# A graph kernel's row pass and support stage: loops of 64 and 32 turns against turns written out

## The chip, the cores and the metric

The kernel runs on one core of a Trainium2 chip. A core has five engines with an instruction stream each: TensorE (PE, matrix products; PEld is its weight load), VectorE (DVE), ScalarE (ACT), GpSimd (POOL) and SyncE (SP, which here only issues transfers). The engines run apart and wait for each other through semaphores. Transfers between the chip's memory (HBM) and the on-chip memory run on 16 DMA engines; SP issues most, POOL issues the indirect ones, whose rows are picked by a list of indices. The metric is the time on the device in microseconds (us), from the first to the last instruction plus a fixed start and end; lower is better.

## The reference, cut to what matters

```python
def layer(h, efeat, src, dst, W1, b1, W2, b2, W3, b3):       # run twice
    m = (h[src] + efeat) @ W1 + b1
    w = softmax over the edges of each dst of sum(h[dst] * m)
    self_msg = where(no edge ends here, h @ W3 + b3, h @ W2 + b2)
    return leaky(self_msg + segment_sum(w * m, dst))

x1 = layernorm(x + h2)                                        # 50000 rows of 128
t  = artanh(|x1|) / |x1| * x1                                 # the row's factor times the row
support = segment_sum(edge_weight * t[dst], src)              # 50000 edges
y  = tanh(|support|) / |support| * support, its norm bounded by 0.996
out = layernorm(x1 + y)
```

Of this, the change touches the code that makes `x1` and the factors (together with sorting the edges by `src`), and the code that makes `support` and `out`.

## The kernel before, in words

Everything runs in phases, one after the other, with a barrier of all engines between them. The edges are sorted by `dst`, two layers run (`fast_layer`, 391 blocks of 128 nodes each), the edges are counted by `src` (`counting_sort`), and then come the two phases of the change.

**The row pass** (`scatter_src_and_rows`) does two things at once. In each of `KC` = 392 turns it places 128 edge records: DVE builds a one-hot matrix (L636), PE counts with three matmuls (L758), DVE reads the rank off the counts (L643), writes the position and the record (L653, L654), and POOL issues one indirect transfer that scatters the 128 records into the sorted list (L596). The records go through 8 slots (`SLOTS`), so that the position of turn n waits for the scatter of turn n - 8. Beside it a group of 32 turns (`GR`) carries one group of 4096 rows through load (SP, L611 and L612, 2 MB each), add (DVE, L669, in four quarters in the group's first four turns), statistics (L676, L683), the short chains of small operations on 32 columns, the scaling on ACT (L788), and the store of 2 MB into the table `xtab` (SP, L619). DVE's program lists, for each turn, rank, one-hot, the row steps that are due, and position.

**The support stage** (`fast_support`) has `SB` = 196 turns, one for each block of 256 nodes. Ahead of a turn, SP gets the sorted records of a gather group (L1699, `r_rg`, one for every four turns), DVE turns them into indices (L1801), POOL gathers eight times 128 rows of `xtab` (L1782), SP puts them in order into `xs` (L1705) and loads the turn's window from there (L1725, L1717). DVE then builds the matrices `A` (L1806, L1812, L1821), PE multiplies (L1949), ACT moves the result and its squares (L1964, L1967). Every 16 turns (`GB`) a group's norms, its 2 MB of rows of `xtab` (SP, L1735, `r_z`), its sums (L1869) and statistics (L1883) follow on DVE, then the scaling on ACT (L1978) and the stores. All these transfers of SP are in one order, written by turn.

**How turns are written.** `fast_turns` writes the first `peeled * ring` turns out, puts the next ones into a hardware loop whose body is `ring` turns long, and writes the last ones out. In the row pass the ring is 64 and one ring is peeled: turns 0 to 63 are written out, turns 64 to 319 are four passes of a loop of 64 turns, turns 320 to 391 are written out. In the support stage the ring is 32 and two are peeled: turns 0 to 63 are written out, 64 to 159 are three passes of a loop of 32, 160 to 195 are written out. Engines that run ahead or behind count their turns accordingly. In a loop the turn's number is a register, so that addresses and the values that waits compare with are worked out from it; in written turns they are constants. POOL's scatters stand in a loop of 8 turns, 49 passes, and PE's counts in a loop of 4 turns, 98 passes. The two layers use `edge_turns`, which writes all turns out. What a turn does, and the order within it, is the same in both forms.

Of the kernel before, what the change touches and what calls it, by code (L numbers as in the profile page):

```python
# [13 lines left out]
NB = -(-N // P)  # L14
NPAD = NB * P
KC = 392
# [11 lines left out]
SB = -(-N // SN)  # L28
# [7 lines left out]
RING = 2 * GB  # L36
RC = -(-NB // P)
GT = 8
GSLOTS = 4
GROUPS = -(-E // (P * GT))  # L40
# [10 lines left out]
def wait_apart(eng, sem, value):  # L51

    eng.wait_ge(sem, value)
    eng.nop(nofuse=True)
# [15 lines left out]
@contextmanager  # L70
def only_if(eng, flag, wanted):

    value = eng.value_load(flag[0:1, 0:1], min_val=0, max_val=1)
    with eng.If(value == wanted):
        yield
# [464 lines left out]
def scatter_src_and_rows(nc, t, nc_b, x, d, consts):  # L540
# [4 lines left out]
    RING = 2 * GR  # L545
    SLOTS = 8
# [5 lines left out]
    with ctx:  # L552
# [15 lines left out]
        s_dve, s_arg, s_fn, s_nrm, s_fac, s_out = (sem(n) for n in ("dve", "arg", "fn", "nrm", "fac", "out"))  # L568

        def turns(eng, body, ahead, behind):  # L570
            fast_turns(eng, body, ahead, behind, RING, KC, 1)

        def group_at(n, distance):

# [12 lines left out]
        with nc.Block() as block:  # L587
            @block.gpsimd
            def _(pool):
                last_row = pool.to_reg(EPAD - 1)  # L590
                with pool.Fori(0, KC // SLOTS) as q:
                    for j in range(SLOTS):

                        pool.wait_ge(s_pos, q * SLOTS + (j + 1))
                        wait_apart(pool, s_rec, q * SLOTS + (j + 1))
                        pool.indirect_dma_start(  # L596
                            out=d["src", "recs"], out_offset=bass.IndirectOffsetOnAxis(ap=pos[:, j:j + 1], axis=0),
                            in_=rec4[:, j, :], in_offset=None, bounds_check=last_row, oob_is_err=False,
                        ).then_inc(s_sc[j], 16)
                for j in range(SLOTS):  # L600
                    pool.wait_ge(s_sc[j], 16 * (KC // SLOTS))
# [30 lines left out]
            def _(dve):  # L632
# [119 lines left out]
                onehot(Block_(0, 0, RING, KC))  # L752
                onehot(Block_(0, 1, RING, KC))
                turns(dve, body, 0, GR - KC % GR)

            @block.tensor
            def _(pe):
                mm = lambda c, w, j, **k: nc.tensor.matmul(bank[c][:, 0:nc_b], w[:, :], oh[:, j, 0:nc_b], skip_group_check=True, **k)  # L758

                for c in range(2):  # L760
                    nc.tensor.matmul(bank[c][:, 0:nc_b], onesf[0:1, :], off[0:1, 0:nc_b], start=True, stop=True, skip_group_check=True)
                with pe.Fori(0, KC // 4) as q:
                    for j in range(4):

                        pe.wait_ge(s_oh, q * 4 + (j + 1))
                        pe.wait_ge(s_rank, q * 4 + (j + 1))
                        mm(j % 2, notbelow, (j - 2) % 4, start=False, stop=True)
                        mm(j % 2, onesb, (j - 1) % 4, start=False, stop=True)
                        mm(j % 2, below, j, start=False, stop=True).then_inc(s_cnt, 1)
# [284 lines left out]
def fast_turns(eng, body, ahead, behind, ring=UN, total=NB, peeled=2):  # L1054


    whole = total // ring
    for k in range(-ahead, peeled * ring):
        body(Block_(0, k, ring, total))
    with eng.Fori(peeled, whole - 1) as q:  # L1060
        for k in range(ring):
            body(Block_(q, k, ring, total))
    for k in range(ring + total % ring + behind):
        body(Block_(whole - 1, k, ring, total))


def edge_turns(eng, body, ahead, behind):

    for k in range(-ahead, NB + behind):
        body(Block_(k // RING, k % RING, RING, NB))  # L1070


def fast_layer(nc, l, hin, hout, src, ea, d, tab, weights, consts):
# [22 lines left out]
    with ctx:  # L1096
# [55 lines left out]
                             "exp", "run", "tot", "AT", "inv", "acol", "place", "A", "O", "own", "pre", "out"))  # L1152

        def turns(eng, body, ahead, behind):
            edge_turns(eng, body, ahead, behind)

        def group_at(n, ahead, size):

# [459 lines left out]
def fast_support(nc, d, tab, out, consts):  # L1618
# [14 lines left out]
    with ctx:  # L1633
# [4 lines left out]
        ring = lambda name: [sem(f"{name}{k}") for k in range(UN)]  # L1638
# [22 lines left out]
            sem(n) for n in ("idx", "loc", "wf", "A", "R", "sup", "dve", "arg", "fn", "mapped", "nrm", "out"))  # L1661

        def turns(eng, body, ahead, behind):
            fast_turns(eng, body, ahead, behind, RING, SB, 2)

        def group_at(n, distance):

# [22 lines left out]
        with nc.Block() as block:  # L1690
# [81 lines left out]
            @block.gpsimd  # L1772
            def _(pool):
                def body(last_row, first):
                    r = first.slot
                    p = TAIL if isinstance(first.q, int) and first.number == GROUPS - 1 else P
                    if first.exists(GSLOTS):

                        wait_apart(pool, s_put[r], first.dma_count(1))
                    wait_apart(pool, s_idx, first.count())  # L1780
                    for c in range(GT):
                        pool.indirect_dma_start(out=xa[0:p, r, c, :], out_offset=None, in_=xtab,  # L1782
                                                in_offset=bass.IndirectOffsetOnAxis(ap=idx[0:p, r, c:c + 1], axis=0),
                                                bounds_check=last_row, oob_is_err=False).then_inc(s_xa[r], 16)

                with only_if(pool, flag, 1):
                    last_row = pool.to_reg(N - 1)
                    fast_turns(pool, lambda first: body(last_row, first), 0, 0, GSLOTS, GROUPS)

            @block.vector  # L1790
            def _(dve):
# [483 lines left out]
```

## Time and profile before

| | before |
|---|---|
| time, median of 3 runs | 3331.54 us (3330.3 to 3333.1) |
| the profiled execution | 3328.59 us, of which 3326.9 us are its span |
| instructions in the profile | 78330 |
| busy: PE, DVE, ACT, POOL | 69%, 85%, 38%, 62% of the span |
| row pass | about 1899 to 2515 us from the span's start |
| support stage | about 2534 us to the end |
| granted TensorE clock in these two | 0.50 in the row pass, 0.5 to 1.0 in the support stage |

The profile counts an engine as busy while an instruction of it runs; waits, jumps, register work and the issuing of transfers are not busy time. "Idle before, releaser" is time in which the engine stood still ahead of an instruction, and what it was waiting for; the releaser "issue" means that the engine waited for nothing that the profile shows. A row marked with an engine and a q (SPq, DVEq) is an instruction of that engine's sequencer.

### The profile page before, as it was taken

Reading aid. Unit: us, or ns where it says so; the run is one execution under the profiler, and the core shown is the slowest. Engines: PE = TensorE matmul, PEld = TensorE weight load, DVE = VectorE, ACT = ScalarE, POOL = GpSimd, SP = SyncE. Lnnn points to the kernel's source line nnn. Section 1 sums busy time; section 2 is a strip of 40 time slices with the busy share of each in tenths; the row PEclk is TensorE's granted clock in tenths of the full one; section 3 lists DMA queues with packets and bytes.
Section 4 is the critical chain, followed back from the end, with each engine's and each line's share of the span. In section 5 each row is a group of like instructions: output and inputs, shape, how many; then the busy total and the mean of one; then the engine's idle time right before and its main releaser. Section 6 shows DMA issues by size and latency. Waiting matters only on the chain. (4 is left out here: it accounts for less than half of the span.)

```text
span 3326.9 us, 78330 instructions
## 1 busy us (share of the span) xinstructions
PE 2290.1 (69%) x16368; PEld 1966.2 (59%) x16368; DVE 2817.7 (85%) x14842; ACT 1266.6 (38%) x5090; POOL 2072.1 (62%) x2385
## 2 busy tenths in 40 slices
PE   2599999999967999999999244444441565555542
PEld 1488889898846989898988211111120554554541
DVE  6399999999956999999999599888992697878877
ACT  0344444444424444444443022322330244443435
POOL 1888777777238887777760067666675766666630
PEclk9999999999978999999999555555555777676776
DMA  1688788787537888787774234334322767686764
GB/s 43 186 232 240 229 240 233 235 232 232 167 96 222 240 243 233 232 237 231 235 211 116 78 127 155 111 122 155 113 90 84 203 188 215 185 224 194 197 183 113
DMA packets 601845, 607.01 MB, mean 182 GB/s; under 512 B 115538, under 2 KB 544708, under 8 KB 595258
## 3 DMA queue, kind: packets, MB, share of 16 engines
q1 hardware_dynamic: 548730, 523.45, 52.3%
q0 software_dynamic: 52672, 78.97, 9.4%
q14 instruction: 325, 2.66, 0.3%
q8 instruction: 118, 1.93, 0.2%
HBM read 419.44 MB, written 182.65 MB: 181 GB/s over the span
## 5 line engine op out<-in xcount | busy, mean ns | idle before, releaser
L1949 PE MATMUL r_p<-r_xg,r_A 128*128 128x128 f32 x2352 | 397.3, 338 | 372.2 <-DVE r_A L1821 370.0
L1949 PEld LDWEIGHTS r_p<-r_xg,r_A 128*128 128x128 f32 x2352 | 364.9, 244 | 404.9 <-DVE r_A L1821 387.9
L1782 POOL DMA_INDIRECT r_xa<-xtab,r_idx x392 | 445.3, 1136 | 252.3 <-DVE r_idx L1801 141.5
L596 POOL DMA_INDIRECT src_sorted<-p_rec,p_pos x392 | 405.5, 1035 | 264.6 <-DVE p_rec L654 179.2
L1288 POOL DMA_INDIRECT q_hs<-h,q_idx x392 | 415.1, 1059 | 245.4 <-DMA q_idx<-in_src_dram 179.8
L1388 DVE TENSOR_SCALAR q_A<-iota_n,q_place,q_acol 96x128 f32<-96x128 f32 x1564 | 516.5, 385 | 0.0
L1288 POOL DMA_INDIRECT q_hs<-in_x_dram,q_idx x392 | 413.2, 1054 | 161.8 <-DMA q_idx<-in_src_dram 99.1
L1546 PE MATMUL q_pX<-q_hb,q_onehot 128*96 128x128 f32 x3128 | 485.1, 278 | 39.3 <-DVE q_prod L1337 37.6
L1568 PE MATMUL q_pO<-q_m,q_A 96*128 96x128 f32 x3128 | 479.3, 275 | 0.0
L1562 PE MATMUL q_pO<-q_w,q_hT 128*128 128x256 f32 x1564 | 468.3, 381 | 0.0
L1458 ACT COPY q_mt<-q_pM 128x128 f32<-128x128 f32 (+1 forms) x784 | 207.2, 264 | 621.4 <-PE q_pM L1534 615.8
L1546 PEld LDWEIGHTS q_pX<-q_hb,q_onehot 128*96 128x96 f32 x3128 | 388.8, 169 | 67.9 <-issue 62.4
L1568 PEld LDWEIGHTS q_pO<-q_m,q_A 96*128 96x128 f32 x3128 | 412.3, 192 | 10.4 <-DVE q_A L1388 5.6
L1297 POOL TENSOR_TENSOR q_eg<-q_hs,q_eg 128x128 f32<-128x128 f32 (+1 forms) x784 | 381.7, 487 | 56.9 <-DMA q_hs<-in_x_dram,q_idx 18.1
L1337 DVE SCALAR_TENSOR_TENSOR q_prod<-q_pX,q_m 96x128 f32<-96x128 f32 x1564 | 377.6, 275 | 25.9 <-PE q_pX L1546 24.3
L1320 DVE TENSOR_SCALAR_CACHE_REDUCE q_onehot<-q_rows,lane 128x192 f32<-128x192 bf16 x782 | 311.8, 399 | 72.5 <-DMA q_rows<-rows 72.5
L758 PE MATMUL src_bank<-src_oh,notbelow 128*128 128x200 bf16 x392 | 136.4, 348 | 338.0 <-DVE src_oh L636 336.1
L788 ACT ACTIVATE p_a<-p_b,p_nrm 128x128 f32<-128x128 f32 (+1 forms) x392 | 153.3, 479 | 521.1 <-DVE p_nrm L696 521.1
L1534 PEld LDWEIGHTS q_pM<-q_w,q_gT 128*128 128x128 f32 (+1 forms) x1568 | 301.6, 198 | 53.8 <-issue 17.6
L758 PEld LDWEIGHTS src_bank<-src_oh,notbelow 128*128 128x128 bf16 x392 | 41.0, 105 | 486.1 <-DVE src_oh L636 486.1
L1474 ACT ACTIVATE q_u<-q_pO,q_has 128x128 f32<-128x128 f32 x782 | 284.5, 364 | 106.4 <-PE q_pO L1568 41.6
L1534 PE MATMUL q_pM<-q_w,q_gT 128*128 128x128 f32 (+1 forms) x1568 | 318.2, 286 | 6.7 <-ACT q_mt L1458 6.5
(273 smaller groups left out, 5013.7 us busy)
## 6 DMA issues: line engine op xcount, KB each, us to landing
q_m<-g SPq DMA_DIRECT2D x782, 96.0 KB
h<-q_o SPq DMA_DIRECT2D x194, 256.0 KB
q_eg<-in_edge_attr_dram SPq DMA_DIRECT2D x96, 512.0 KB
g<-q_mt SPq DMA_DIRECT2D x96, 512.0 KB
r_xg<-xs SPq DMA_DIRECT2D x196, 198.0 KB
q_rows<-rows SPq DMA_DIRECT2D x196, 192.0 KB
xtab<-p_a SPq DMA_DIRECT2D x12, 2112.0 KB
xs<-r_xa SPq DMA_DIRECT2D x48, 528.0 KB
```

The source lines that it names most:

```text
L596: pool.indirect_dma_start(out=d["src", "recs"], out_offset=bass.IndirectOffsetOnAxis(ap=pos[:, j:j + 1], axis=0), in_=rec4[:, j, :], in_of ...
L1288: pool.indirect_dma_start(out=hs[0:p, r, c, :], out_offset=None, in_=hin, in_offset=bass.IndirectOffsetOnAxis(ap=idx[0:p, r, c:c + 1], axi ...
L1297: nc.gpsimd.tensor_tensor(eg[0:p, r, c, :], hs[0:p, r, c, :], eg[0:p, r, c, :], ALU.add).then_inc(s_added, 1)
L1320: V.tensor_scalar(onehot[:, b, k, :], rows[:, b, k, :], lane[:, 0:1], None, ALU.is_equal, ALU.add, accum_out=cnt[:, n.slot:n.slot + 1]).th ...
L1337: last = V.scalar_tensor_tensor(prod[:, v % 2, j, :], pX[v % 2][0:LANES, j * P:(j + 1) * P], 1.0, m[:, v, j * P:(j + 1) * P], ALU.mult, AL ...
L1388: last = V.tensor_scalar(A[:, v % 4, j, :], iota_n[0:LANES, :], place[:, j, v:v + 1], acol[:, j, v:v + 1], ALU.is_equal, ALU.mult)
L1534: T.matmul(pM[0:p, 0:P], gT[:, t.slot % 2, 0:p], w1[:, :], start=True, stop=True).then_inc(s_M, 1)
L1546: last = T.matmul(pX[v % 2][0:LANES, j * P:(j + 1) * P], onehot[:, v % UN // HG, v % HG, j:W:2], hb[:, v % HB, :], start=True, stop=True)
L1562: T.matmul(pO[v % 2][:, 0:2 * P], hT[:, v, :], w23[:, :], start=False, stop=False, skip_group_check=True)
L1568: last = T.matmul(pO[v % 2][:, 0:P], A[:, v % 4, j, :], m[:, v, j * P:(j + 1) * P], start=False, stop=(j == 1), skip_group_check=True)
L1782: pool.indirect_dma_start(out=xa[0:p, r, c, :], out_offset=None, in_=xtab, in_offset=bass.IndirectOffsetOnAxis(ap=idx[0:p, r, c:c + 1], ax ...
L1949: last = nc.tensor.matmul(pR[k][:, h * P:(h + 1) * P], A[:, k, j, h * P:(h + 1) * P], xg[:, k, j, 0:P], start=(j == 0), stop=(j == SJ - 1))
```

## The change

Three places that chose a loop now write all turns out. `turns` in the row pass and in the support stage, POOL's program in both, and PE's in the row pass are written with Python loops, and the helper that the layers use gets the ring and the count as arguments under a new name. No wait, transfer, slot or order within a turn is changed.

```diff
@@ scatter_src_and_rows
         def turns(eng, body, ahead, behind):
-            fast_turns(eng, body, ahead, behind, RING, KC, 1)
+            written_turns(eng, body, ahead, behind, RING, KC)
@@ its POOL program
-                with pool.Fori(0, KC // SLOTS) as q:
+                for q in range(KC // SLOTS):
                     for j in range(SLOTS):
@@ its PE program
-                with pe.Fori(0, KC // 4) as q:
+                for q in range(KC // 4):
                     for j in range(4):
@@
-def edge_turns(eng, body, ahead, behind):
-
-    for k in range(-ahead, NB + behind):
-        body(Block_(k // RING, k % RING, RING, NB))
+def written_turns(eng, body, ahead, behind, ring=RING, total=NB):
+
+    for k in range(-ahead, total + behind):
+        body(Block_(k // ring, k % ring, ring, total))
@@ fast_layer
         def turns(eng, body, ahead, behind):
-            edge_turns(eng, body, ahead, behind)
+            written_turns(eng, body, ahead, behind)
@@ fast_support
         def turns(eng, body, ahead, behind):
-            fast_turns(eng, body, ahead, behind, RING, SB, 2)
+            written_turns(eng, body, ahead, behind, RING, SB)
@@ its POOL program
-                    fast_turns(pool, lambda first: body(last_row, first), 0, 0, GSLOTS, GROUPS)
+                    written_turns(pool, lambda first: body(last_row, first), 0, 0, GSLOTS, GROUPS)
```

## Rows read from the trace of the kernel before

**Rows 1.** Busy time by stretch, one row group of 32 turns each; columns named in the first line.

```profile
core 0: us, PE busy (x) PEld busy (x) DVE busy (x) ACT busy (x) POOL busy (x), PEclk, DMA share, GB/s
...
2005.69:2053.89 48.20, 21.53 (x96) 9.03 (x96) 44.28 (x273) 12.65 (x34) 33.45 (x33) 0.50 0.40 134
2053.89:2108.17 54.28, 21.65 (x96) 9.02 (x96) 43.86 (x274) 12.65 (x34) 37.43 (x36) 0.50 0.41 144
2108.17:2154.50 46.33, 21.52 (x96) 9.03 (x96) 43.74 (x273) 12.65 (x34) 28.96 (x28) 0.50 0.33 110
...
2403.70:2450.00 46.30, 21.64 (x97) 9.04 (x96) 43.41 (x274) 12.65 (x34) 33.02 (x33) 0.50 0.41 139
2450.00:2495.20 45.20, 21.74 (x97) 9.01 (x96) 43.31 (x274) 12.65 (x34) 33.32 (x33) 0.50 0.20 69
```

**Rows 2.** DVE's waits in the row pass: total us, times, longest us.

```profile
DVE src_scr L643 <- issue: 19.9, 3, 6.7
...
DVE p_pos L653 <- DMA src_sorted<-p_rec,p_pos: 11.7, 10, 2.0
```

**Rows 3.** The row pass around a loop's jump back, in order of time: start, us.

```profile
2098.99 0.35 SPq L619 DMA_DIRECT2D xtab<-p_a  x1
...
2100.82 0.16 DVE L654 COPY p_rec<-src_recs 128x4 f32 x1
...
2106.05 0.97 POOL L596 DMA_INDIRECT src_sorted<-p_rec,p_pos  x1 [0.30 <-issue]
2107.64 0.42 DVE L643 SCALAR_TENSOR_TENSOR src_scr<-iota_b,src_blk,src_bank 128x200 f32<-128x200 f32 x1 [6.66 <-issue]
```

**Rows 4.** DMA queues in 2100.5 to 2105 us, then in 2105 to 2108.5 us.

```profile
q1 hardware_dynamic: 109, 1.84, 100.8%
...
q14 instruction: 2, 0.02, 1.5%
```

**Rows 5.** DVE's wait for the scatter's slot in 2403.6 to 2449.9 us (written turns).

```profile
DVE p_pos L653 <- DMA src_sorted<-p_rec,p_pos: 1.3, 1, 1.3
```

**Rows 6.** Register work on DVE's sequencer by line: count, ns min/median/max.

```profile
L636 DVEq FUSED_REGOPS  x256: 46/46/71, 2005.2 to 2402.4; - x128
...
L1806 DVEq FUSED_REGOPS  x96: 69/69/113, 2784.9 to 3137.5; - x96
```

**Rows 7.** PE's count matmuls in the row pass, and what they wait for.

```profile
L758 PE MATMUL src_bank<-src_oh,notbelow 128*128 128x200 bf16 x392 | 136.4, 348 | 338.0 <-DVE src_oh L636 336.1
```

**Rows 8.** Waits in written code of the two layers, 130 to 1760 us.

```profile
DVE q_prod L1337 <- issue: 1.6, 4, 0.9
...
PEld q_pX L1546 <- issue: 59.1, 108, 5.1
...
POOL q_hs L1288 <- issue: 113.7, 642, 4.6
```

**Rows 9.** Busy time in the support stage, one group of 16 turns each (columns of Rows 1).

```profile
2687.30:2745.80 58.50, 37.84 (x238) 35.05 (x239) 51.71 (x248) 30.99 (x136) 39.85 (x38) 0.80 0.77 216
...
2862.40:2925.00 62.60, 32.99 (x194) 29.71 (x193) 49.55 (x236) 28.06 (x122) 39.57 (x35) 0.75 0.69 194
...
2982.60:3044.20 61.60, 33.09 (x196) 29.82 (x194) 49.41 (x235) 28.03 (x123) 37.50 (x33) 0.78 0.70 197
3044.20:3102.20 58.00, 32.08 (x191) 29.42 (x192) 46.21 (x224) 24.55 (x108) 36.93 (x33) 0.71 0.75 204
```

**Rows 10.** DVE's waits in 2862.4 to 2925.0 us.

```profile
DVE r_idx L1801 <- DMA r_rg<-src_sorted: 6.2, 1, 6.2
DVE r_loc L1806 <- issue: 2.4, 1, 2.4
```

**Rows 11.** SP's issues after a store: mid-loop, then at a jump back.

```profile
2844.87 0.41 SPq L1735 DMA_DIRECT2D out_dram<-r_z  x1
2846.19 0.34 SPq L1725 DMA_DIRECT2D r_rec<-src_sorted  x1
...
2901.90 0.41 SPq L1735 DMA_DIRECT2D out_dram<-r_z  x1
2909.13 0.34 SPq L1725 DMA_DIRECT2D r_rec<-src_sorted  x1
```

## The prediction

> **What bounds the kernel now.** I read the page first, for the share of DVE (85% of the span) and for where each phase begins, then busy time by stretch, cut at the first add of each row group, so that equal work is compared with equal work; then the waits of DVE in the same stretches, then single instructions in order of time where two equal stretches differ.
>
> The row pass is bound by DVE. In a row group of 32 turns DVE is busy 43.3 to 44.3 us of 45.2 to 48.2 us, whatever else goes on, while POOL is busy 33 us and PE 22 us [rows 1]. PE's stream waits 336 us for DVE's one-hots [rows 7]. Every microsecond that DVE stands still in this phase is a microsecond of the kernel, since a barrier follows. DVE stands still in two ways: three times for 19.9 us in all with no releaser but "issue", and ten times for 11.7 us in all for a slot of the scatter [rows 2]. The three stand where the loop of 64 turns jumps back: the last instruction of a pass starts at 2100.82, the first of the next pass at 2107.64, after 6.66 us [rows 3]. Four passes have three jumps back, and there are three such waits. Entering the loop at 2005 us and leaving it at 2403 us cost no such wait.
>
> The support stage is not bound by one engine. DVE is busy 46 to 52 us of the 58 us that a group of 16 turns takes, the DMA engines for some 0.7 of it [rows 9], and once in a group DVE waits some 6 us for the records `r_rg`, which SP has to issue behind the 2 MB of `r_z` [rows 10]. Two groups are longer than their neighbours, 62.6 and 61.6 us against 58.0 us; they are the two with a jump back in them (three passes, two jumps), with a wait of DVE for "issue" of 2.4 us in the one shown [rows 9, 10] and 2.2 us in the other. SP stalls there too: after the same store it takes 1.3 us to its next issue in the middle of a pass, and 7.2 us at the jump [rows 11].
>
> **The change part by part.** The same kernel has both forms of a turn, side by side. So the price of the loop is the difference between equal stretches.
>
> *Row pass, DVE.* The looped part lies between the first add at 2005.69 and the one at 2403.70: 8 row groups in 398.0 us. The written group behind it takes 46.30 us [rows 1]. Eight of them are 370.4 us, so the gain is **27.6 us**. It can be split. The jumps are 19.9 us. The two remaining parts work against each other. A looped group with no jump and no slot wait takes 46.33 us (2108.17 to 2154.50) [rows 1], a written one takes 46.30 us although it holds a slot wait of 1.3 us [rows 1, 5]; so a written group is some 1.3 us faster net of waits, which eight times is 10.6 us. This fits the register work of 46 ns that DVE's sequencer does in a looped turn, once at L636 alone in each of the 256 turns, or 1.5 us in a group [rows 6]. Against it, the slot wait comes back in the groups behind a jump: during the 6.66 us POOL works off its backlog at 1.27 us a scatter, 0.97 busy and 0.30 between two [rows 3], and the group behind has no slot wait. Three such groups at 1.3 us are 3.9 us. 19.9 + 10.6 - 3.9 = 26.6 us, within a microsecond of the direct difference. I take the direct one, for it needs no split. Its ends: if all eight go as the written group with no slot wait, 45.20 us [rows 1], the gain is 36.4 us; if only the jumps go and the slot waits come back, it is 19.9 - 3.9 = 16 us.
>
> What is late next in this phase is the slot wait. POOL needs 32 times 1.27 us, 40.6 us, and some 2 us more in the four adds, 43 us of a group of 46.3 us. Its backlog is local, as in the written groups, and not yet a bound.
>
> *Row pass, PE and POOL.* Their short loops become long streams. Both are behind DVE: PE sits idle for 338 us before its counts [rows 7], and POOL's step there and in the support stage is about 1.3 us, in written turns as in looped ones. I cost both at nothing. The cover is PE's idle time, about 0.9 us in a turn, and eight scatter slots for POOL. Without it a stall of either would be paid by DVE (the rival below).
>
> *Support stage.* The two groups with a jump are 4.6 and 3.6 us longer than the 58.0 us of a looped group without one [rows 9]. So the gain is **8.2 us**. A written group takes 58.5 us [rows 9], no less than a looped one, although DVE's sequencer does 69 ns of register work less per turn [rows 6]: what DVE saves there it waits for `r_rg` [rows 10]. I take nothing for it. Ends: only DVE's own waits of 2.4 and 2.2 us go, 4.6 us; or the register work is gained too, 96 times 69 ns or 6.6 us, 14.8 us in all. SP's wait at the jump, 5.9 us beyond its usual step [rows 11], lies in the same microseconds as DVE's and is in the difference already; that of POOL and ACT is behind both.
>
> *Code to fetch.* Written turns are fetched once, but so was the loop's body on each pass: in the middle of the wait two packets of the instruction queue land [rows 4]. What is new is the code of PE's and POOL's short loops in the row pass, fractions of a megabyte in all beside some 6 MB of rows in each group; at the stage's DMA share of 0.40 [rows 1] I take nothing.
>
> Sum: 27.6 + 8.2 = **35.8 us**. Against the profiled execution, 3328.6 us, that is 3292.8 us. That execution is 2.9 us below the median of the runs, 3331.5 us, and the median is what will be compared: 3331.5 - 35.8 = 3295.7, **3296 us**.
>
> **The rivals.**
>
> *The support stage gives nothing (3304 us).* `r_rg` comes behind `r_z`, and a DVE that arrives earlier only waits longer for it: 6.2 us of wait per group could swallow 4 us [rows 10]. Against it: SP, which issues `r_rg`, is held at the jump as well [rows 11], and the lengthening is there in the period from one `r_z` to the next, in which that wait is contained [rows 9]. Row pass alone: 3331.5 - 27.6 = 3303.9.
>
> *Only the jumps' own waits go (3311 us).* The written group's pace comes from where it stands, near the end, not from its form. Then 16 us and 4.6 us, 3310.9 us.
>
> *More than the sum (3280 us).* 36.4 and 14.8 us, if slot waits stay away and register work counts in both phases.
>
> *The wait is no matter of the jump (3320 us).* In the first 4.5 us of the wait the 2 MB store of `xtab`, issued at 2098.99, fills the DMA engines, 100.8%, and no code lands; the two packets of code come as soon as it is through [rows 3, 4]. If code waits behind that store wherever it is fetched, written turns meet the same store once in a group, the 19.9 us stay, and only the 10.6 us of register work go: 3320.9 us. The Trainium skill, "Advanced Engine Details and Errata", Control Flow Timing, leans this way: it gives a compare-and-branch about 108 ns, by which five jumps on DVE would be worth about half a microsecond, and the sum about 3331 us. Against it: written groups issue the same store at the same place, and DVE has no wait for "issue" in them. What is waited for is code that is not there after a jump, and the store makes it late.
>
> *Long streams stall PE or POOL, and the kernel gets slower (3345 us).* In the row pass PE stands between two steps of DVE in each turn, with about one turn of slack, and it now streams its code beside 4 MB of loads and 2 MB of stores a group. Written code of the layers shows such stalls: up to 5.1 us on PE, up to 4.6 us on POOL, but DVE 1.6 us in all [rows 8]. The price is up to 5 us a stall less the slack of some 0.9 us, 4.1 us; from 9 stalls on the gain of 35.8 us is gone, and with one in each of the 12 groups, 49 us, the kernel takes 3331.5 + 49 - 35.8 = 3344.7 us. Against it: in 1630 us of the layers, at a DMA share of 0.7 to 0.8, waits of several microseconds on PE can be counted on one hand, that at the start of the second layer included, and DVE's own long stream has none. The Trainium skill, "Runtime: NRT & Kernel Launch", Instruction fetch mechanics, goes further: crossing a block of code in a straight stream is mostly hidden, which would leave this rival nothing; the 5.1 us [rows 8] say that it is not always so.
>
> *The change does nothing.* Only if the phases were not reached as loops; the register work [rows 6] shows that they are.
>
> **How the numbers follow.** Forecast 0.60; support gives nothing 0.12; only the jumps 0.08; more than the sum 0.05; no matter of the jump 0.06; slower 0.06; no change 0.03. The range holds the first three, 0.80: around the forecast I allow 12 us below, for part of the 14.8 and 36.4 us, and up to the 3311 us of "only the jumps", with the spread of runs of 3 us on top: 3284 to 3316 us. 0.2% is 6.7 us, about what a measurement of this kernel can tell from no change; all cases but the last two are faster by more: faster 0.91, same 0.03, slower 0.06.
>
> **What would show it.** Right: no wait of DVE for "issue" at L643 or L1806; every row group from the third to the eleventh between 45 and 46.7 us, with one slot wait of 1 to 1.5 us in it; no period of `r_z` above 60 us; row pass ending 27 us and support stage another 8 us earlier. Wrong: waits for "issue" of several microseconds at new places on DVE, PE or POOL; DVE waiting for the counts of PE; slot waits of more than 3 us in a group; or periods of `r_z` that stay at 61 us, with the wait at L1801 grown.

## The result, and the profile after

The changed kernel takes 3292.9 us (median of 4 runs, 3291.8 to 3298.5) against 3330.9 us for the kernel before, a ratio of 0.9893 with an interval of 0.9879 to 0.9907. By the ratio that is 35.6 us less (1.07% of 3330.9, with an interval of 31 to 40 us); the two medians are 38.0 us apart. The forecast was 35.8 us less, and 3296 us. The profiled execution takes 3291.8 us against 3328.6 us, 36.8 us less.

The page of the changed kernel, its head and the two queues that carry code:

```profile
span 3290.1 us, 75160 instructions
...
PE 2277.8 (69%) x16368; PEld 1955.5 (59%) x16368; DVE 2804.6 (85%) x14842; ACT 1267.7 (39%) x5090; POOL 2075.3 (63%) x2385
...
q8 instruction: 135, 2.21, 0.3%
q14 instruction: 314, 2.57, 0.3%
```

Before, the profile held 78,330 instructions, and the two code queues 118 and 325 packets with 1.93 and 2.66 MB; so the written turns take fewer instructions, and 4.78 MB of code in place of 4.59 MB.

Row groups of the row pass after the change, cut at the first add of each; the last line is the eight that had been looped:

```profile
core 0: us, PE busy (x) PEld busy (x) DVE busy (x) ACT busy (x) POOL busy (x), PEclk, DMA share, GB/s
...
2003.45:2050.30 46.85, 21.68 (x97) 9.00 (x96) 43.47 (x273) 12.65 (x34) 32.90 (x33) 0.50 0.42 138
2050.30:2096.85 46.55, 21.47 (x97) 9.02 (x96) 42.94 (x274) 12.65 (x34) 33.43 (x33) 0.50 0.41 139
2096.85:2143.09 46.24, 21.60 (x97) 9.00 (x96) 43.56 (x274) 12.65 (x34) 32.90 (x33) 0.50 0.40 140
...
2377.02:2423.37 46.35, 21.67 (x97) 9.01 (x96) 43.27 (x274) 12.65 (x34) 33.09 (x32) 0.50 0.40 139
2423.37:2467.92 44.55, 21.70 (x97) 8.99 (x96) 42.94 (x273) 12.65 (x34) 32.99 (x33) 0.50 0.21 70
2003.45:2377.02 373.57, 173.12 (x769) 72.03 (x768) 347.78 (x2178) 101.21 (x272) 264.74 (x257) 0.50 0.41 138
```

Set them against [rows 1]: the groups of 54.28 us are gone, and the eight take 373.6 us in place of 398.0 us. DVE's waits in the row pass, against [rows 2]:

```profile
DVE p_pos L653 <- DMA src_sorted<-p_rec,p_pos: 16.8, 14, 2.0
DVE p_pos L653 <- DVE p_st L676: 2.4, 12, 0.5
DVE p_pos L653 <- issue: 0.5, 2, 0.3
```

The 19.9 us of "issue" at L643 have no line any more. The slot wait has grown from 11.7 to 16.8 us, and from 10 to 14 times. In the eight groups alone it grew from 7.0 to 11.5 us.

The support stage, four groups of 16 turns from one `r_z` to the next; the second and the third are the two that had a jump back [rows 9]:

```profile
2661.37:2720.32 58.95, 37.11 (x240) 34.08 (x240) 51.53 (x248) 31.24 (x139) 41.58 (x38) 0.80 0.77 212
...
2835.95:2893.53 57.58, 31.70 (x193) 29.07 (x192) 47.28 (x229) 26.03 (x114) 38.23 (x34) 0.76 0.74 207
2951.59:3007.53 55.94, 31.41 (x187) 28.57 (x187) 47.48 (x229) 25.48 (x110) 35.50 (x32) 0.73 0.76 206
3007.53:3066.11 58.58, 30.98 (x200) 28.04 (x199) 47.37 (x230) 26.99 (x120) 38.58 (x34) 0.80 0.76 210
```

62.60 became 57.58 us and 61.60 became 55.94 us, 10.7 us together. The eleven periods from the first `r_z` to the twelfth are 639.6 us before and 628.9 us after; the other nine changed by less than 1 us each and give nothing together. DVE's waits there from 2600 us on, which leaves out the start of the stage, and SP's issues at the place of a former jump [rows 11]:

```profile
DVE r_idx L1801 <- DMA r_rg<-src_sorted: 63.6, 11, 9.8
DVE r_cols L1845 <- ACT r_cols L1988: 18.6, 12, 3.9
DVE r_z L1869 <- DMA r_z<-xtab: 12.2, 2, 6.6
```

```profile
2875.48 0.40 SPq L1735 DMA_DIRECT2D out_dram<-r_z  x1
2876.64 0.33 SPq L1725 DMA_DIRECT2D r_rec<-src_sorted  x1
```

1.2 us from the store to the next issue, where it had been 7.2 us. The largest part of what remains of DVE's waiting is for the transfer of `r_rg`, 63.6 us.

The 36.8 us of the two profiled executions by place: 1.8 us come ahead of the row pass, 25.5 us from the row pass (24.4 of them in the eight groups), 10.75 us from the support stage, and 1.3 us are lost between the two. The kernels below show that the start of the row pass scatters from 1912 to 1921 us with no edit ahead of it, so the 1.8 us is not the change's.

### The profile page after: what moved, and what is told of

It reads as the page before. It is cut to its first block and busy times, and to the rows that moved or that the text cites. A ratio compares the mean times of both kernels' runs of the same rounds, so it can differ in the third digit from the quotient of the medians.

```text
span 3290.1 us, 75160 instructions
## 1 busy us (share of the span) xinstructions
PE 2277.8 (69%) x16368; PEld 1955.5 (59%) x16368; DVE 2804.6 (85%) x14842; ACT 1267.7 (39%) x5090; POOL 2075.3 (63%) x2385
## 5 line engine op out<-in xcount | busy, mean ns | idle before, releaser
L1949 PE MATMUL r_p<-r_xg,r_A 128*128 128x128 f32 x2352 | 385.1, 332 | 374.1 <-DVE r_A L1821 374.1
L1949 PEld LDWEIGHTS r_p<-r_xg,r_A 128*128 128x128 f32 x2352 | 354.5, 238 | 404.9 <-DVE r_A L1821 404.1
L1568 PEld LDWEIGHTS q_pO<-q_m,q_A 96*128 96x128 f32 x3128 | 412.2, 192 | 10.4 <-DVE q_A L1388 5.6
L1534 PEld LDWEIGHTS q_pM<-q_w,q_gT 128*128 128x128 f32 (+1 forms) x1568 | 302.0, 199 | 52.9 <-issue 16.8
```

The source lines that it names most:

```text
L1534: T.matmul(pM[0:p, 0:P], gT[:, t.slot % 2, 0:p], w1[:, :], start=True, stop=True).then_inc(s_M, 1)
L1568: last = T.matmul(pO[v % 2][:, 0:P], A[:, v % 4, j, :], m[:, v, j * P:(j + 1) * P], start=False, stop=(j == 1), skip_group_check=True)
L1949: last = nc.tensor.matmul(pR[k][:, h * P:(h + 1) * P], A[:, k, j, h * P:(h + 1) * P], xg[:, k, j, 0:P], start=(j == 0), stop=(j == SJ - 1))
```

## The experiments

**The two parts apart.** First the changed kernel with the support stage looped again:

```
-            written_turns(eng, body, ahead, behind, RING, SB)
+            fast_turns(eng, body, ahead, behind, RING, SB, 2)
-                    written_turns(pool, lambda first: body(last_row, first), 0, 0, GSLOTS, GROUPS)
+                    fast_turns(pool, lambda first: body(last_row, first), 0, 0, GSLOTS, GROUPS)
```

> Only the row pass is written out (DVE, PE, POOL, SP, ACT); the support stage keeps its loops. Theory (each phase pays for its own jumps back and register work, and the phases add up): the row pass ends some 25 us earlier, no wait of DVE for issue at L643, the support stage keeps its two long groups of about 62 us: 3305 us. Rival (part of the gain in the support stage comes from how the row pass ends): more or less than 25 us, with the support stage other than before's by over 2 us.

Measured: 3309.2 us, ratio 0.9929 (0.9909 to 0.9948), 4 us more than expected, which is inside the interval. The eight row groups take 373.2 us, as after. The support stage keeps two periods of 62.0 and 62.5 us, with two waits of DVE for "issue" of 5.0 us together; its eleven periods take 637.5 us, 8.6 more than after.

Then the row pass looped again, the support stage written:

```
-            written_turns(eng, body, ahead, behind, RING, KC)
+            fast_turns(eng, body, ahead, behind, RING, KC, 1)
-                for q in range(KC // SLOTS):
+                with pool.Fori(0, KC // SLOTS) as q:
-                for q in range(KC // 4):
+                with pe.Fori(0, KC // 4) as q:
```

> Only the support stage is written out; the row pass keeps its loops. Theory: two long groups of 62 us become 58 us, 8 us, and at most 3 us more from register work: 3320 to 3323 us. Rival (what DVE saves at the jump it waits for r_rg): 3331 us, with the wait at L1801 longer by 4 us in the two groups.

Measured: 3318.6 us, ratio 0.9961 (0.9947 to 0.9975). The eight groups take 397.9 us, as before, and the eleven periods of `r_z` 630.1 us, 9.5 us less than before, none above 58.73. The time is 1.4 us below the range that I had given. By the ratios the row pass is worth 0.71% (23.6 us) and the support stage 0.39% (13.0 us), with intervals of some 6 and 5 us to each side; together 36.6 us, against the 35.6 us of both. The parts add, and the rival by which the support stage gives nothing falls.

**Which engine's loop is it?** The row pass with DVE alone written, the loops of PE (4 turns a pass) and POOL (8 turns) kept, the support stage looped:

```
-            written_turns(eng, body, ahead, behind, RING, KC)
+            (written_turns(eng, body, ahead, behind, RING, KC) if eng is nc.vector
+             else fast_turns(eng, body, ahead, behind, RING, KC, 1))
```

> In the row pass DVE alone is written out; SP, ACT, POOL and PE keep their loops there, and the support stage keeps all of its loops. Theory (DVE bounds the phase, the other engines' loops are covered): the same as with the whole row pass written, 3305 us. Rival (the jumps of PE, 97 of them, or of POOL and SP are on the path as well): DVE waits for counts or slots, and 5 to 20 us of the 25 us are missing, 3310 to 3325 us.

Measured: 3306.0 us, ratio 0.9924 (0.9906 to 0.9942), the same as with everything in the row pass written (0.9929). Its eight groups:

```profile
2008.87:2385.71 376.84, 173.29 (x769) 72.08 (x768) 348.62 (x2177) 101.20 (x272) 264.28 (x257) 0.50 0.41 137
```

That is 3.3 us more than after. In these eight groups the slot waits are 14.1 us against 11.5, and DVE's busy time is 0.8 us more. The reverse, everything of the change but DVE's row pass:

```
-            written_turns(eng, body, ahead, behind, RING, KC)
+            (fast_turns(eng, body, ahead, behind, RING, KC, 1) if eng is nc.vector
+             else written_turns(eng, body, ahead, behind, RING, KC))
```

> The changed kernel, but DVE alone keeps its loop of 64 turns in the row pass; PE, POOL, SP and ACT are written out, and so is the support stage. It is the counterpart of the run in which DVE alone was written out. Theory (the row pass's gain is DVE's): the three waits of 6.6 us stay, the eight groups take 396 to 398 us, and only the support stage's 11 us are gained: 3319 us. Rival (the other engines' loops held DVE up too, by the 3 us that DVE alone fell short): eight groups in 393 us or less, 3314 us.

Measured: 3325.9 us (10 runs), ratio 0.9982 (0.9972 to 0.9991). I had expected 3319; the row pass began at 1920 us in the profiled execution, 6 us later than before, for no reason in the edit. Its own eight groups, and DVE's waits, answer the question without that:

```profile
2060.50:2115.07 54.57, 21.65 (x96) 9.05 (x96) 43.98 (x274) 12.65 (x34) 37.45 (x36) 0.50 0.42 143
...
2011.42:2412.05 400.63, 172.75 (x768) 72.17 (x768) 351.50 (x2177) 101.21 (x272) 265.75 (x257) 0.50 0.39 129
```

```profile
DVE src_scr L644 <- issue: 20.1, 3, 6.9
```

The eight groups take 2.6 us more than before, and the slot waits in them are 9.6 us in place of 7.0. So with DVE looped nothing of the row pass's gain is there, and with DVE alone written all but 3.3 us of it is. What writing out the other engines does by itself is small and has no steady sign: 3.3 us less beside a written DVE, 2.6 us more beside a looped one.

**Is it the branch, or the code behind it?** The row pass in loops of one pass each, so that at the end of a pass DVE still meets the loop's end, but goes on to the code that lies next. The compiler puts the loop's variable in as a constant, so the register work goes too; the support stage is looped.

```
+def single_passes(eng, body, ahead, behind, ring, total):
+    ...
+    for at in range(1, whole - 1):
+        with eng.Fori(at, at + 1) as q:
+            for k in range(ring):
+                body(Block_(q, k, ring, total))
+    ...
-            written_turns(eng, body, ahead, behind, RING, KC)
+            single_passes(eng, body, ahead, behind, RING, KC)
```

> The row pass as four loops of one pass each, the support stage with its loops. The compiler folds the register into constants, but on each engine a branch to the instruction behind it stays between two passes of 64 turns, where the jump back was. Theory (the 6.66 us are for code that is not there after a jump back to far code, and the branch itself is cheap): waits of DVE there under 0.5 us each, 3305 us as with the row pass written out. Rival (any taken branch makes the engine fetch anew): three waits of 6.6 us on DVE, less 3.9 us of slot waits, 3321 us.

Measured: 3305.2 us, ratio 0.9914 (0.9892 to 0.9936), that of the row pass written. The eight groups take 373.8 us. DVE's waits:

```profile
DVE p_pos L653 <- DMA src_sorted<-p_rec,p_pos: 18.2, 17, 2.3
...
DVE src_scr L643 <- issue: 0.8, 3, 0.4
```

Three waits of 0.4 us at most stand where three of 6.6 us had stood. The branch that ends a pass is still there. Here it is in this kernel (count, ns least, median and most, first and last start):

```profile
L1073 DVEq COMPARE_BRANCH  x4: 43/43/50, 2097.0 to 2377.7; - x4
```

And here in the kernel before, where four of the seven belong to the row pass and three to the support stage:

```profile
L1060 DVEq COMPARE_BRANCH  x7: 55/63/74, 2100.9 to 3141.7; - x7
```

The kernel with single passes shows only that a branch that goes on to the next code is cheap; it has no jump back. That a jump back need not wait either, the kernel before shows. These are its jumps back, from the start of the branch to the next instruction of the engine's sequencer in the loop, with the number of instructions that the trace has for one pass:

| engine, stage | turns in a pass | instructions in a pass | us from branch to next | packets of code, of any engine, in that time |
|---|---|---|---|---|
| PE, row pass | 4 | 22 | 0.3 | one, in 97 jumps |
| POOL, row pass | 8 | 26 | 0.2 | two, in 48 jumps |
| SP, row pass | 64 | 24 | 0.2 | none |
| ACT, row pass | 64 | 72 | 0.2 | none |
| DVE, row pass | 64 | 852 | 6.5 | one at each jump |
| ACT, support stage | 32 | 263 | 0.2 to 0.3 | none |
| SP, support stage | 32 | 511 | 3.9 | three at each jump |
| DVE, support stage | 32 | 656 | 2.9 to 3.1 | one at each jump |

So the price is not that of the branch, and not that of going back 64 turns, which SP and ACT do in the row pass for 0.2 us. It comes where a pass holds many instructions, and there a packet of code comes each time before the engine goes on. PE's loop in the support stage, 450 instructions a pass, goes on after 0.3 us, so the length at which the wait begins is not the same for all engines, and these kernels do not show where it lies.

**Does the wait follow the jump?** The kernel before, with the loop's body shifted by 20 turns against the row groups, so that the jump no longer falls behind the 2 MB store:

```
+def shifted_turns(eng, body, ahead, behind, ring, total, shift):
+    ...
+    for k in range(-ahead, ring + shift):
+        body(Block_(0, k, ring, total))
+    with eng.Fori(1, whole - 1) as q:
+        for k in range(shift, ring + shift):
+            body(Block_(q, k, ring, total))
+    for k in range(shift, ring + total % ring + behind):
+        body(Block_(whole - 1, k, ring, total))
-            fast_turns(eng, body, ahead, behind, RING, KC, 1)
+            shifted_turns(eng, body, ahead, behind, RING, KC, 20)
```

> The kernel before, with all of its loops, but the row pass's loop of 64 turns begins 20 turns later on every engine (turns 84 to 339), so that its jumps back fall into the second half of a row group, where no 2 MB transfer is under way. Theory (a jump needs some 2.2 us of fetch, as in the support stage, and the other 4.4 us of the 6.66 were the store of xtab in front of it): three waits of 2 to 2.5 us on DVE, 13 us less; the three slot waits behind the old jumps come back, 4 us more: 3321 us. Rival (the jump costs its 6.6 us wherever it stands): 3334 us.

Measured: 3327.0 us (10 runs), ratio 0.9988 (0.9978 to 0.9997). DVE's waits in the eight groups (2006.5 to 2403.3 us), and the first instruction after the first jump:

```profile
DVE p_pos L653 <- DMA src_sorted<-p_rec,p_pos: 11.4, 13, 2.2
DVE src_scr L643 <- issue: 11.0, 5, 3.2
DVE src_scr L643 <- PE src_bank L758: 3.1, 2, 1.5
```

```profile
2140.38 0.42 DVE L643 SCALAR_TENSOR_TENSOR src_scr<-iota_b,src_blk,src_bank 128x200 f32<-128x200 f32 x1 [3.24 <-issue]
```

The long wait moved with the jump, from 2107 to 2140 us, and halved: 3.24, 2.94 and 2.91 us at the three jumps, against 6.66 us [rows 3]. No wait stayed where the store is issued. The code packet tells the same. Before, the branch starts at 2100.90, a packet starts at 2105.64, when the store is through, and DVE's sequencer goes on at 2107.43; here it is 2137.07, 2138.36 and 2140.15. From the packet on, both take 1.8 us; what the store adds is the 3.4 us by which the packet comes later. So both halves of the question that I left to a rival have an answer: with the store in front the wait is 6.66 us, without it about 3.0 us.

The time was a miss in size, some 4 us of gain where 10 us was expected. With 10.8 us less of waiting at the jumps (9.1 us in place of 19.9) one would expect the eight groups near 387 us, and they take 396.8 us. About 5 us of it stand right behind the jumps: 2.3 us after each one DVE stops a second time, for 1.54 and 1.52 us with PE's counts as the releaser and for 1.62 us with "issue". So a jump without the store costs 4.5 to 4.8 us in all, and the three 13.8 us. Another 4.4 us are slot waits, 11.4 us in place of 7.0. That a shorter stop gives POOL less time to work off its backlog is my reading; no run varied it alone.

**The slot wait is what is late next.** The changed kernel with 16 scatter slots:

```
-    SLOTS = 8
+    SLOTS = 16
-                for q in range(KC // SLOTS):
-                    for j in range(SLOTS):
+                for n in range(KC):
+                    j = n % SLOTS
```

> The changed kernel with 16 slots for the scatter's records in place of 8. Theory (the slot waits, 16.8 us in the changed kernel, are a local backlog of POOL that deeper slots absorb, since POOL needs 43 us of a group of 46.4): a row group takes 45.1 us, 15 us less than the changed kernel, 3278 us. Rival (POOL is the bound behind DVE): slot waits move to later turns and over 8 us of them stay, 3285 us or more.

Measured: 3275.4 us, ratio 0.9836 (0.9819 to 0.9852), 17.5 us less than after. No wait for a slot is left in the row pass, and the eight groups take:

```profile
2004.00:2362.64 358.64, 172.82 (x768) 72.48 (x768) 344.05 (x2178) 101.20 (x272) 264.54 (x255) 0.50 0.42 144
```

44.8 us each, 14.9 us less in all, about the 11.5 us of slot waits and 3.7 us of DVE's busy time (347.78 to 344.05). DVE is now busy for 96% of the stretch.

**What is late next in the support stage?** `r_rg` requested four turns earlier, with 8 slots and then with 16:

```
-    GET, INDEX, PUT, WINDOW = 21, 18, 10, 5
+    GET, INDEX, PUT, WINDOW = 25, 18, 10, 5
```

> The changed kernel with the sorted records of a gather group got 25 turns ahead instead of 21, seven turns before DVE wants them in place of three. Theory (DVE's wait for r_rg of some 6 us per group of 16 turns stands because it is issued right behind the 2 MB of r_z; DVE is next at 46 to 47 us busy): the wait falls below 1 us in each of 9 groups, the groups take 50 to 54 us, 30 to 60 us less: 3233 to 3263 us. Rival (the DMA engines or the gathers on POOL bound the stage, and the wait moves to r_rec, r_z or the windows): groups stay above 57 us, 3285 us.

> The two edits before together. Theory: both gains add up, since the phases are apart: 3220 to 3250 us. Rival (the support stage does not gain): 3278 us.

Measured: 3291.0 us, ratio 0.9882 (0.9865 to 0.9899), and 3269.3 us, 0.9813 (0.9794 to 0.9831). The first is 2 us from the changed kernel, where 30 us or more was hoped for, and the second 6 us below the one with 16 slots alone, 19 us above its range. DVE's largest wait in the support stage of the first, from 2600 us on as in all such lines here:

```profile
DVE r_z L1869 <- DMA r_z<-xtab: 66.9, 12, 9.4
```

The 63.6 us for `r_rg` turned into 66.9 us for `r_z` itself. Next I moved the use of `r_z` two turns later, in the second of them:

```
-                          (add_first, 8, 0), (add_second, 9, 0), ...
+                          (add_first, 10, 0), (add_second, 11, 0), ...
-                    turns(dve, body, INDEX, START + 13)
+                    turns(dve, body, INDEX, START + 15)
```

> The changed kernel with 16 scatter slots and the records got 25 turns ahead, and in the support stage the adds and all steps behind them two turns later, so that r_z has six turns to land in place of four. Theory (with r_rg out of the way, DVE waits for r_z, 5.5 us in each group; each later turn is worth about 1.5 to 2.5 us): the wait at L1869 falls to 1 to 2 us a group, groups of 53 us, 40 us less than with both edits: 3230 us. Rival (POOL's gathers, 4 times 8 of 1.3 us in each group, 42 us, or the DMA engines set the pace): the wait moves to r_rec or into SP, groups stay at 57 us: 3265 us.

and then also its load two turns earlier:

```
-    ZLOAD, APPLY, STORE = START + 4, START + 17, START + 18
+    ZLOAD, APPLY, STORE = START + 2, START + 17, START + 18
```

> As the run before, and r_z loaded two turns earlier as well. Theory: the rest of the wait for r_z goes, 10 us less than the run before. Rival (SP now has to wait for the store that it issued a turn before, and everything behind it on SP's queue waits too): slower than the run before by up to 3 us a group.

Measured: 3274.0 us, ratio 0.9824 (0.98 to 0.9848), and 3263.8 us, 0.9797 (0.9774 to 0.9821). The first is 5 us slower than the kernel it was made from, with the wait where its rival had it, at `r_rec`; the second gains the 10 us that I gave it, but not by the theory, for the wait for `r_z` had gone already. The largest wait of DVE in the support stage, in the first and in the second:

```profile
DVE r_loc L1805 <- DMA r_rec<-src_sorted: 79.6, 28, 8.9
```

```profile
DVE r_loc L1805 <- DMA r_rec<-src_sorted: 69.6, 17, 7.0
```

Whatever is scheduled, some 64 to 80 us of waiting stays and only changes its name. So the lead alone was not what was short. In each of these kernels the small transfer that SP issues next behind the 2 MB of `r_z` is held up: in the first ten groups its issue takes 4.8 to 9.0 us. In the kernel with 16 slots and the early `r_rg`, SP's own issues, and all issues of `r_rg` (ns, least, median, most):

```profile
2814.30 0.38 SPq L1734 DMA_DIRECT2D r_z<-xtab  x1
2814.78 7.37 SPq L1698 DMA_DIRECT2D r_rg<-src_sorted  x1
...
L1698 SPq DMA_DIRECT2D r_rg<-src_sorted x49: 342/398/8516, 2489.4 to 3099.3; - x49
```

The issue of `r_rg` behind `r_z` takes 7.37 us in place of 0.4. So the last kernel loads `r_z` in four pieces of 512 KB, four turns apart, each waiting for the store of its own quarter alone:

```
-                def load_z(first):
+                def load_z(first, c):
-                        for c in range(GB // CHUNK):
-                            sp.wait_ge(s_st[first.slot // CHUNK + c], first.dma_count(1))
+                        sp.wait_ge(s_st[first.slot // CHUNK + c], first.dma_count(1))
-                    first = group_at(n, ZLOAD)
-                    if first:
-                        load_z(first)
+                    for c in range(GB // CHUNK):
+                        first = group_at(n, 11 + c * CHUNK)
+                        if first:
+                            load_z(first, c)
```

> The changed kernel with 16 scatter slots, the records got 25 turns ahead, and in the support stage the 2 MB of r_z loaded as four pieces of 512 KB, four turns apart, each behind the store of its own four blocks, the last one four turns ahead of the adds. Theory (in every version something small on SP's queue, r_rg, r_z itself or r_rec, waits 5 to 7 us behind the one large transfer of the group, and that is what keeps the group at 57 us): no wait of DVE above 3 us in a group, groups of 50 to 54 us, 3220 to 3245 us. Rival (the sum of the transfers sets the pace, at a DMA share of 0.73 to 0.80): the waits spread, groups stay at 56 to 58 us, 3262 us or more.

Measured: 3220.5 us, ratio 0.9669 (0.9653 to 0.9685). DVE's waits in the support stage, SP's issues around a piece and all of `r_rg`, and two groups of 16 turns, first piece to first piece:

```profile
DVE r_z L1870 <- DMA r_z<-xtab: 15.2, 9, 3.5
DVE r_cols L1846 <- ACT r_cols L1989: 13.8, 9, 3.9
DVE r_loc L1807 <- DMA r_rec<-src_sorted: 7.3, 5, 3.5
```

```profile
2795.21 0.58 SPq L1734 DMA_DIRECT2D r_z<-xtab  x1
2796.84 0.40 SPq L1734 DMA_DIRECT2D out_dram<-r_z  x1
2797.99 0.55 SPq L1724 DMA_DIRECT2D r_rec<-src_sorted  x1
...
L1698 SPq DMA_DIRECT2D r_rg<-src_sorted x49: 314/384/433, 2494.4 to 3067.7; - x49
```

```profile
2816.81:2868.80 51.99, 32.07 (x192) 29.26 (x192) 47.09 (x229) 26.19 (x113) 37.35 (x33) 0.76 0.83 233
2868.80:2923.52 54.72, 30.79 (x193) 28.26 (x194) 48.54 (x234) 26.09 (x113) 37.54 (x35) 0.81 0.78 221
```

A group of the kernel with the whole `r_z`, for comparison:

```profile
2814.30:2871.61 57.31, 31.64 (x192) 29.02 (x191) 47.58 (x229) 25.91 (x113) 38.10 (x33) 0.76 0.76 208
```

The waits for transfers fall from 73.7 us (70.3 for `r_z` and 3.4 for `r_rec` in the kernel with the whole `r_z`) to 22.5 us, and no issue of `r_rg` takes more than 0.43 us. Single waits still reach 3.5 and 3.9 us, above the 3 us that I had given. Eight groups in the middle take 423.5 us (2656.67 to 3080.12), 52.9 us each, where the whole `r_z` gives 458.5 us (2699.65 to 3158.19), 57.3 us each, and the DMA engines move more in the same time, 221 to 233 GB/s in place of 208. This version beats both kernels: 110 us below the one before, 72 us below the one changed. It differs from the one with the whole `r_z` in three things at once: the size of a transfer, the turn (pieces 11, 15, 19 and 23 turns behind the group's first, in place of all of it 22 turns behind), and the store that each waits for. Earlier loading by two turns gave 10 us, in the kernel with the later adds; what each of the three is worth here was not tried apart.

## Why the prediction was right, point by point

**The wait belongs to the jump back, and it is for code.** Shown from five sides: written turns have none of it, a DVE looped alone has all of it (20.1 us), a loop's end that goes on to the next code has 0.4 us at most, a jump moved by 20 turns takes its wait along, and a packet of code starts inside each wait of DVE at a jump, and in none of the row pass's jumps of SP and ACT, which do not wait. Of the two packets that the prediction put in the middle of the wait [rows 4], one is inside (2105.64) and one behind it (2108.07). The rival of the `xtab` store (0.06) had half of a truth: the store makes the fetch late, from 3.0 to 6.66 us, but code that is read straight on behind the same store shows no wait of DVE. The Trainium skill's 108 ns for a compare-and-branch ("Advanced Engine Details and Errata", Control Flow Timing) is in keeping with the 0.4 us or less of a loop's end that stays in place, and with the 0.2 us of a short pass's jump back; it is no price for the jump of a long pass, where DVE waited 2.2 to 7.0 us.

**Row pass: 27.6 us predicted, 24.4 us measured; the terms that were mis-sized are the pace of a written group and, less, the slot wait.** By the split: the jumps gave their 19.9 us. The pace net of jumps and slot waits went from 398.0 - 19.9 - 7.0 = 371.1 us to 373.6 - 11.5 = 362.1 us, 9.0 us where I had 10.6. The slot waits took back 4.5 us where I had 3.9. So the sum by the split, 26.6 us, was nearer than the direct difference that I preferred. That difference took one written group, 46.30 us with one slot wait of 1.3 us [rows 1, 5], for eight; their mean is 46.7 us. Net of slot waits that one takes 45.0 us and the eight 45.3 us each, which is 2.1 of the 3.2 us; the other 1.1 us are slot waits, 11.5 us in place of 10.4, ten of them in eight groups and up to 2.0 us each. I had said that every group would stay at or below 46.7 us: four of the nine are above, the longest 47.3 us. How the 9.0 us divide is not shown. DVE's busy time in the eight groups fell by 3.9 us of it (351.7 to 347.8), which leaves 5.1 us of gaps, less than the 11.8 us of register work that L636 alone would make at 46 ns [rows 6]; and of the 852 instructions of a looped pass some 290 are register work. So most of that work was hidden before, and that the prediction's 10.6 us "fit" L636's 1.5 us a group was luck. No kernel kept the register work without the loop.

**Support stage: 8.2 us predicted, 10.75 us measured.** The place was right: the two groups with a jump gave 10.7 us, the other nine nothing, and the register work there gave nothing, as I had it. The reason that I gave for that last point was weak: the written group of 58.5 us is not equal work, for DVE is busy 51.71 us in it and 46.21 us in the looped one of 58.0 us [rows 9]. What shows it is that the former looped groups without a jump kept their length. The size was low since I compared the two long groups with a looped one of 58.0 us, and they came out at 57.6 and 55.9 us. The two experiments that do one part alone give 8.6 and 9.5 us, both below 10.75. The same eleven periods take 637.5 to 641.8 us in the five kernels that loop this stage as the kernel before does and 628.1 to 630.4 us in the four that write it out with the same schedule, 9.8 us apart in the mean. So of the 2.5 us above the forecast about 1 us is scatter and 1.6 us stay. How the gain divides is open: DVE's own waits were 4.6 us of it, SP stopped at the same jumps for 3.9 us each, and no kernel wrote out DVE alone or SP alone here.

**PE, POOL and the code at nothing.** Right: PE's loop and POOL's cost at most the 3.3 us of the third experiment while they stood, and long streams stall neither into DVE. The longest waits for "issue" in the two stages after are 1.8 us on PE's weight loads, once, and 2.3 us on POOL, and DVE has no wait for PE's counts in the eight groups. The slower rival (3345 us) had its condition, stalls of 5 us, nowhere here. That agrees with the Trainium skill, "Runtime: NRT & Kernel Launch", Instruction fetch mechanics, by which a straight stream's crossings are mostly hidden.

**The total is nearer than its terms.** Against the profiled execution, 24.4 + 1.1 (the rest of the row pass) + 10.75 - 1.3 = 34.9 us come from the two stages and what lies between them, 35.8 was forecast, and 1.8 us came by chance ahead of them. A row pass 3.2 us short and a support stage 2.5 us over nearly cancelled. That the total fits so closely is luck: the interval of the measured gain is 9 us wide, and the two ways of reading it, ratio and medians, are 2.4 us apart. The upper end of the stated range, 3316 us, is also 2 us above the 3311 and 3 us that it is made of.

## What to carry to other kernels

Where an engine that sets the pace runs a long loop body, look for its waits without a releaser at the points of the jump, count them, and compare equal stretches with and without one. Count the instructions in a pass, not the turns. In a stage that one engine bounds, as the row pass here, only that engine's loop has to be written out. After such a gain, look at once for the wait that was resting behind the stop: here one constant (8 to 16 slots) gave half as much again. And when a wait only changes its name each time something is requested earlier, try cutting the big transfer in front into pieces that are spread over the turns: that gave 49 us, more than the change itself.

## What the runs showed that I had not expected

- Writing the turns out barely changes the code that is fetched. Over the eight row groups the code queues deliver 32 packets after and 30 before, 0.31 and 0.25 MB. That the loop of 64 turns was fetched anew on each of its passes fits this count, but the packets do not name their engine.
- DVE's wait at the jump depends on the traffic: 2.9 to 3.2 us without the 2 MB store, 6.6 to 7.0 us behind it, in a loop of the same 64 turns.
- Moving the jump away from the store saved 4 us where 10.8 us of waiting went at the jumps: a second stop of 1.5 to 1.6 us followed each of them, which the stops of 6.66 us had not.
- Taking away 11.5 us of slot waits also took 3.7 us off DVE's busy time for the same 2178 instructions. No run says why.
- The time at which the row pass begins scatters by 9 us (1912 to 1921 us) between kernels that are equal up to there, more than some of the differences in question. Stretches cut at the same instruction settle what medians of whole runs leave open.

Not tried: the register work kept while the jump goes, loops of DVE with fewer turns in a pass, the wait after a jump at other loads of the DMA engines, one engine's loop alone in the support stage, and pieces of `r_z` of other sizes or all loaded at the old turn.
